# ScalarE clips the ternary weights by Sign, the last layer's parameters reach the tokens by DMA, and the engines' orders are redone

## The diff under test

The clip of the weights moves: GpSimd now only scales and rounds, and ScalarE applies Sign to the rounded number less the rounding constant and writes bfloat16; VectorE's subtraction is gone. The parameters are written as float32 into `a_mod` (in the first layer's weights), two of the six blocks get one added, a DMA stores them in a scratch in DRAM, and 32 DMAs (one for each sequence, 3 KB broadcast to 32 partitions) bring them into `dmod`. The three-way split, the 16 products, the 16 ScalarE copies and the one-hot matrix with its load are gone. The eight background slots of the spreading are gone, and all four order strings are new.

```diff
-SPREAD_FROM = 18 + len(CHAIN_AT)
-SPREAD_AT = spread(2 * TILES * HALVES, range(SPREAD_FROM, SPREAD_FROM + 8))
-SLOTS = SPREAD_FROM + 8
+SLOTS = 18 + len(CHAIN_AT)
...
-MERGES = {"PE": ("100b100100bb111001100000bbb11111001100100b00b011000001010011bb1110011bb000bb111000100001001bbbb10011"
...
+MERGES = {"PE": ("1110b0110000100bb1000001101b001110b01b1b0001b100100001011b11001000bbbb10110111100b00b100b11111000101"
...
-        pparts = w3c[0:3 * B, 4608 - OUT6:4608]
-        ptmp = w0[0:B, 6 * P:12 * P]
...
-        onehot = w0[0:3 * B, 0:NTOK // 2].bitcast(BF16)
+        a_mod = w0[0:B, 0:OUT6]
...
             sp.dma_start(rows[:], rows_in.broadcast_to([P, NROWS])).then_inc(S("rows_in"), 16)
+            sp.wait_ge(S("params_ready"), 1)
+            sp.dma_start(mods, a_mod).then_inc(S("mods_out"), 16)
+            sp.wait_ge(S("mods_out"), 16)
             for c in range(HALVES):
-                sp.wait_ge(S("gated", c), nth("gated", 1))
-            sp.dma_start(onehot, onehot_in).then_inc(S("onehot_in"), 16)
+                for q in range(SEQ):
+                    t, s = q // PER, q % PER
+                    sp.dma_start(dmod[c][T * s:T * (s + 1), t, :], mods[c * SEQ + q:c * SEQ + q + 1, :].broadcast_to([T, OUT6]))\
+                      .then_inc(S("dmod_in", c), 16)
...
                     nc.gpsimd.tensor_scalar(w3[:, at:at + n], w3[:, at:at + n], winv[:, w:w + 1], ROUND, ALU.mult, ALU.add)\
-                      .then_inc(S("w_scaled"), 1)
-                    pool.wait_ge(S("w_scaled"), i + 1)
-                    nc.gpsimd.tensor_scalar(w3[:, at:at + n], w3[:, at:at + n], ROUND + 1.0, ROUND - 1.0, ALU.min, ALU.max)\
                       .then_inc(S("w_rounded"), 1)
...
+                for i in CLIP_AT.get(slot, ()):
+                    _, at, n = PIECES[i]
+                    act.wait_ge(S("w_rounded"), i + 1)
+                    nc.scalar.activation(w3q[:, at:at + n], w3[:, at:at + n], ACT.Sign, bias=C("unround"))\
+                      .then_inc(S("w_ready"), 1)
...
-                for k in SPREAD_AT.get(slot, ()):
-                    c, t, part = k // (2 * TILES), k // 2 % TILES, k % 2
-                    act.wait_ge(S("dmod_ps"), k + 1)
-                    nc.scalar.activation(dmod[c][:, t, part * 384:(part + 1) * 384], psF[:, 0:384], ACT.Copy)\
-                      .then_inc(S("dmod_sb"), 1)
...
-                dst = (a_out if n in (0, 2) else a_y)[:, i * w:(i + 1) * w]
+                if n == 4 and i == 0:
+                    for half in range(HALVES):
+                        dve.wait_ge(S("gated", half), nth("gated", 1))
+                dst = (a_out if n in (0, 2) else a_mod if n == 4 else a_y)[:, i * w:(i + 1) * w]
...
-                for half in range(HALVES):
-                    dve.wait_ge(S("gated", half), nth("gated", 1))
                 for j in (1, 4):
-                    v = done(V.tensor_scalar(a_y[:, j * P:(j + 1) * P], a_y[:, j * P:(j + 1) * P], 1.0, None, ALU.add))
-                after(v)
-                v = done(V.tensor_copy(pparts[0:B, :], a_y[:, 0:OUT6]))
-                after(v)
-                v = done(V.tensor_tensor(ptmp, a_y[:, 0:OUT6], pparts[0:B, :], ALU.subtract))
-                after(v)
-                v = done(V.tensor_copy(pparts[B:2 * B, :], ptmp))
-                v = done(V.tensor_copy(a_q[:, :], ptmp))
-                after(v)
-                v = done(V.tensor_tensor(ptmp, ptmp, a_q[:, :], ALU.subtract))
-                after(v)
-                V.tensor_copy(pparts[2 * B:3 * B, :], ptmp).then_inc(S("params_ready"), 1)
+                    last = V.tensor_scalar(a_mod[:, j * P:(j + 1) * P], a_mod[:, j * P:(j + 1) * P], 1.0, None, ALU.add)
+                last.then_inc(S("params_ready"), 1)
...
-                for i in CLIP_AT.get(slot, ()):
-                    _, at, n = PIECES[i]
-                    dve.wait_ge(S("w_rounded"), i + 1)
-                    V.tensor_scalar(w3q[:, at:at + n], w3[:, at:at + n], ROUND, None, ALU.subtract).then_inc(S("w_ready"), 1)
...
-                        dve.wait_ge(S("dmod_sb"), 2 * TILES * (c + 1))
+                        dve.wait_ge(S("dmod_in", c), 16 * SEQ)
...
-                for k in SPREAD_AT.get(slot, ()):
-                    c, t, part = k // (2 * TILES), k // 2 % TILES, k % 2
-                    pe.wait_ge(S("params_ready"), 1)
-                    pe.wait_ge(S("onehot_in"), 16)
-                    if k:
-                        pe.wait_ge(S("dmod_sb"), k)
-                    tile = c * TILES + t
-                    mm(psF[:, 0:384], onehot[:, tile * P:(tile + 1) * P], pparts[:, part * 384:(part + 1) * 384],
-                       start=True, stop=True).then_inc(S("dmod_ps"), 1)
...
                     if k == 0:
-                        pe.wait_ge(S("dmod_sb"), 2 * TILES * HALVES)
+                        pe.wait_ge(S("chain_taken"), len(MULTIPLIED))
```

More of the change, by code:

```diff
@@ L112 @@
 W3_LOADS = 8
-def spread(n, slots):
-    return {s: range(n * k // len(slots), n * (k + 1) // len(slots)) for k, s in enumerate(slots)}
 def by_columns(slots):
@@ new lines @@
+MERGES = {"PE": ("1110b0110000100bb1000001101b001110b01b1b0001b100100001011b11001000bbbb10110111100b00b100b11111000101"
+                "11bbbb100b11000bb1000b010001bb1b111bb1bb0b0bb1110b0bbb001b0bb11100bb00110110b00100011001100010001001"
+                "1b01011010b1110111bb00110010011b110001101000000110011b0001110110111110011100000000000111000010b01101"
+                "1111111001000000111110111101111000010000001110001100001100011101111111111111100001101111110"),
+          "DVE": ("101b10000011100000bbbb00bbb11100000011100110100000bb111111000111000010b111bbbb01bb11110010b111011000"
+                "0bb0001111bb100b00b00b0011b110bb011bb0bb0b1bb011b0b11b0b01100b11bbbb0010101101010b000011100101000001"
+                "01100b0101110000bbb1111100011110bb111000000111111000110001111000000110111001000110011010000011111000"
+                "1011101001101111010000111110000110100011001100000010111100110110111010011111100100111111111"),
+          "ACT": ("111101000001bbb000000b0111101110000b0001b0b0000111111b01bb10011b00100bb0001111111111000b0bb11bbbbb11"
+                "11b000000bb0000110b0001111bbb1111bbbb00bbbb000000011101001111b11000000001110111100bb000b000011b0bbb1"
+                "1001110010111111111bb00b0011b11100001100011100000001bb1110111111100000000100100001101101000011101110"
+                "01000101101b1101110001001110010001000111110001010001010011101111001111101101110001111110111"),
+          "POOL": ("110100b000b10000001b110011111101bb01b1000100001100001100b000b110100011100b0b0bbb000100111111b1bbb1bb"
+                "0b11010000b111100bbbbb001bbb11111b000001bbbbb0b1011bbbbbb1110110b01b000111111000b1011000010000b00111"
+                "1010011000101001111001000101111001001100011111001b111b11010000010111111110b111110000100100000100b000"
+                "1010000000001110111101100000000000111111111100000b00011111111010011111010010111001111111111")}
@@ L270, in others_pv, with build @@
     return sum(step == "pv" and c != half for step, _, c in order[:order.index(("out", use, half))])
-def build(nc, x_in, cond_in, condT_in, w0_in, w1_in, w2_in, w3_in, cols_in, rows_in, arows_in, const_in, onehot_in, out):
+def build(nc, x_in, cond_in, condT_in, w0_in, w1_in, w2_in, w3_in, cols_in, rows_in, arows_in, const_in, mods, out):
     ctx = ExitStack()
@@ L1651 @@
     put("inv_n", np.tile(np.array([[1.0 / (r * c) for _, r, c in TERN]], f4), (P, 1)))
-    onehot = np.tile(np.repeat(np.eye(B, dtype=mb.dt.np(BF16)), T, axis=1), (3, 1))
     arrays = dict(x_in=a["x"].reshape(NTOK, P), cond_in=a["cond_1024"], condT_in=a["cond_1024"].T, w0_in=w0, w1_in=w1,
-                  w2_in=w2, w3_in=w3, cols_in=cols, rows_in=rows, arows_in=arows, const_in=const, onehot_in=onehot)
+                  w2_in=w2, w3_in=w3, cols_in=cols, rows_in=rows, arows_in=arows, const_in=const)
     arrays = {k: np.ascontiguousarray(v) for k, v in arrays.items()}
@@ L1659 @@
     out = nc.dram_tensor("out", (NTOK, P), mb.dt.from_np(np.dtype(f4)), kind="ExternalOutput").ap()
-    build(nc, out=out, **args)
+    mods = nc.dram_tensor("mods", (B, OUT6), mb.dt.from_np(np.dtype(f4)), kind="Internal").ap()
+    build(nc, mods=mods, out=out, **args)
     r = run_bass_kernel_spmd(nc, [arrays], core_ids=[0])
```

## The program it belongs to

```python
x = L0(x, cond)   # causal attention, 16 heads, and an MLP, modulated by cond
x = L1(x, cond)   # linear attention
x = L2(x, cond)   # attention and an MLP, modulated by cond
x = L3(x, cond)   # ternary (BitNet) layer with a gated scan

# L3
def _weight_quant(w):
    scale = 1.0 / jnp.clip(jnp.mean(jnp.abs(w)), 1e-05)
    return jnp.clip(jnp.round(w * scale), -1, 1) / scale
def _bitlinear(x, w, nw, b=None):
    xn = x * rsqrt(mean(square(x)) + 1e-08) * nw
    y = _act_quant(xn) @ _weight_quant(w).T
    return y if b is None else y + b

h = _bitlinear(silu(c), wa0, na0)                # the parameter chain: five small products
h = _hgrn_mlp(h, wa1, na1, wa2, na2)
h = _rmsnorm(_bitlinear(h, wa3, na3, ba3), wr, 1e-06)
params = _bitlinear(h, wa4, na4, ba4)            # 32 x 768, one row for each sequence
s_msa, sc_msa, g_msa, s_mlp, sc_mlp, g_mlp = jnp.split(params, 6, axis=1)
mx = _layernorm(x) * (1 + sc_msa[:, None, :]) + s_msa[:, None, :]
...                                              # products with wi, wf, wg, a scan, wo
x = x + g_msa[:, None, :] * attn_out
mlp_in = _layernorm(x) * (1 + sc_mlp[:, None, :]) + s_mlp[:, None, :]
x = x + g_mlp[:, None, :] * _hgrn_mlp(mlp_in, wm1, nm1, wm2, nm2)
```

## Baseline

| what | value |
|---|---|
| time, median of 3 | 300.97 us (300.6 to 303.07) |
| profiled execution: own time, span | 301.36 us, 299.6 us |
| PE, PEld busy | 195.4 us (65%), 113.3 us (38%) |
| DVE busy | 222.6 us (74%) |
| ACT busy | 145.5 us (49%) |
| POOL busy | 103.3 us (34%) |
| mean granted TensorE clock | 0.753 |

### Its profile

How to read it: one execution, slowest core, us unless ns; L and a number is a source line. 1 busy time by engine, 2 the same in 40 slices (tenths; PEclk the granted TensorE clock), 3 DMA queues, 4 the chain that set the end, 5 groups by cost and what they waited for, 6 DMA issues and landing times.

```text
span 299.6 us, 6799 instructions
## 1 busy us (share of the span) xinstructions
PE 195.4 (65%) x2665; PEld 113.3 (38%) x2667; DVE 222.6 (74%) x632; ACT 145.5 (49%) x331; POOL 103.3 (34%) x143
## 2 busy tenths in 40 slices
PE   0597898889893844576997477876455743337452
PEld 0464565444361733134563333422233521113241
DVE  4757534476789998799879789748785488886983
ACT  2048453776540120002563312465779865568872
POOL 8421000037687945344101141303330343242630
PEclk9999555799997565579898979999755555555957
DMA  7755572000001000000000000000000000000001
GB/s 232 323 162 165 161 190 70 0 2 0 0 6 27 0 4 2 0 0 5 2 4 2 0 2 1 1 0 0 0 2 0 1 0 1 0 0 0 21 0 53
DMA packets 4671, 10.79 MB, mean 36 GB/s; under 512 B 656, under 2 KB 2848, under 8 KB 4480
## 3 DMA queue, kind: packets, MB, share of 16 engines
q1 hardware_dynamic: 4320, 10.10, 10.8%
q10 hardware_dynamic: 288, 0.25, 0.3%
q0 software_dynamic: 32, 0.02, 0.0%
HBM read 9.84 MB, written 0.52 MB: 35 GB/s over the span
## 4 chain that ended last, share of the span: by engine, by line
DVE 32%; PE 16%; ACT 10%; issue 8%; POOL 7%; DVEq 0%; another core or an unknown queue 0%; POOLq 0%; ACTq 0%
DVE stats L837 3%; DVE w3q L1016 3%; ACT w L690 3%; DVE xn L849 2%; PE psA L1323 2%; POOL rstd L561 1%; DVE X L1158 1%; PE psB L1323 1%; DVE mx L1221 1%; PE psD L1316 1%; PE psF L1364 1%; DVE mv L840 1%; ACT kbd L761 1%; POOL rms L561 1%; DVE vbd L1272 1%
## 5 line engine op out<-in xcount | busy, mean ns | idle before, releaser
L559 POOL TENSOR_SCALAR veps<-mv 128x4 f32<-128x4 f32 x16 | 4.2, 260 | 80.3 <-DVE mv L840 80.3
L690 ACT ACTIVATE w<-vbd,const,afac 128x128 f32<-128x128 f32 x40 | 16.4, 494 | 7.5 <-DVE afac L1067 7.5
L569 POOL TENSOR_TENSOR xm<-xs,modB 128x512 f32<-128x512 f32 x10 | 11.4, 1141 | 23.7 <-DVE xs L1107 23.7
L1316 PE MATMUL psD<-const,pr 128*128 128x128 f32 x64 | 14.3, 371 | 6.9 <-ACT pr L806 6.9
L849 DVE TENSOR_SCALAR xn<-X,mv,rstd 128x128 f32<-128x128 f32 x40 | 15.5, 449 | 2.9 <-issue 2.3
L561 POOL TENSOR_TENSOR rstd<-veps,const 128x4 f32<-128x4 f32 x16 | 16.5, 1033 | 1.3
L1323 PE MATMUL psA<-const,xn 128*128 128x128 f32 x40 | 11.0, 374 | 8.4 <-DVE xn L849 8.4
L1316 PEld LDWEIGHTS psD<-const,pr 128*128 128x128 f32 x64 | 10.9, 192 | 11.7 <-ACT pr L806 9.5
L729 ACT ACTIVATE kbd<-psB,cols 128x512 f32<-128x512 f32 x8 | 5.5, 686 | 18.8 <-PE psB L1475 18.8
L1124 DVE TENSOR_REDUCE smax<-psD 128x16 f32<-128x512 f32 x8 | 5.5, 689 | 11.8 <-PE psA L1436 10.6
L715 ACT ACTIVATE pr<-sub 128x512 f32<-128x512 f32 x16 | 9.8, 626 | 9.1 <-DVE sub L1128 9.1
(11 more groups left out here) (283 smaller groups left out, 646.0 us busy)
## 6 DMA issues: line engine op xcount, KB each, us to landing
w<-w_in SPq DMA_DIRECT2D x8, 584.0 KB, 3.8
w<-w_in SPq DMA_DIRECT2D x1, 1152.0 KB, 9.8
w<-w_in SPq DMA_DIRECT2D x2, 384.0 KB, 6.4
w<-w_in SPq DMA_DIRECT2D x1, 768.0 KB, 7.1
rows<-rows_in SPq DMA_DIRECT2D x1, 768.0 KB, 8.7
X<-x_in SPq DMA_DIRECT2D x2, 256.0 KB, 4.5
out<-X SPq DMA_DIRECT2D x4, 128.0 KB, 1.9
arows<-arows_in SPq DMA_DIRECT2D x1, 504.0 KB, 7.5
```

The source lines that it names most:

```text
L569: nc.gpsimd.tensor_tensor(seqs(xm[c][:]), seqs(xs[c][:]), over_tokens(modB[:, m, :], c), ALU.add)\
L690: nc.scalar.activation(zr3[3 * c + slot][:, t * P:(t + 1) * P], z3[3 * c + slot][:, t * P:(t + 1) * P], ACT.Identity, bias=C("round"), sca ...
L1316: last = nc.tensor.transpose(bank[:, t * P:(t + 1) * P], src(t), ident)
```

## Forecast, written ahead of the run

VectorE was taken to bound the kernel while weights are rounded and the second layer runs (28.42 of 30 us busy). 301 - 7.5 - 6 = 287.5, with 1.5 us given back: 289 us, range 280 to 298.

## Timing with the edit

New time over old: 0.9619, so faster.

The kernel after takes 289.86 us (median of 4, 288.41 to 290.12), beside 300.79 us for the kernel before in the same runs: ratio 0.9619, 95% interval 0.9552 to 0.9687. The profiled execution took 289.96 us, its span is 288.2 us. The kernel before spreads from 294.1 to 305.3 us over all its executions, and a ratio given here compares fast executions alone (of 19 of the kernel before in the first set of experiments only 3 count as fast), so a ratio and the two medians beside it can differ by over a per cent.

The account below looks back on a forecast made before the run.

Parts of the forecast that it names:

- two terms that were too large: VectorE's 17 subtractions removed, 7.5 us, and the parameters' split, products and copies replaced by transfers, 6 us.
- The subtraction off VectorE: While weights are rounded and the second layer runs: removing 17 VectorE subtractions saves some 7.5 us, 5.4% of 140 us.
- Parameters by transfers: Ahead of the last layer: a store and 32 transfers replace split, products and copies, saving 6 of 10 us.
- the prediction's own next sentence: From 192.4 us, transfers give half 0 its parameters at about 204.5 (old use from about 205.4), half 1 at 214.5.
- The estimate of the transfers: Parameter transfers before the last layer: at the weights' load rate, 1.5 MB for a half take 10 us.
- The new orders: Whole kernel: 1.5 us given back for Signs ahead of other ScalarE work, new orders' waits and a lower granted clock.
- Weights ready earlier: Weight rounding: GpSimd loses its second pass, 12.4 of 26.0 us, so weights and the small chain behind are ready earlier.
- Strongest way to the slow side: 32 broadcasts at 768 KB in 8.7 us or worse: half 1's last layer 15 us late, near 306 us; slower 0.07.

## Looking back

### Why the prediction was right in its time and wrong in its sum

The prediction said 289 us (280 to 298), and 289.86 us was measured. That the time came out is luck: two terms that were too large (13.5 us together) made up for one that was missing, the gain of the new orders (7.6 us).

The main cause: the new orders bring most of the gain. The code alone, under the old orders, took 297.4 us against 302.4 (1.6% by the medians; ratio 0.991, interval 0.9855 to 0.9966); the same code with the new orders took 289.9, another 7.6 us (ratio to the kernel before 0.9619, 0.9552 to 0.9687). The code frees VectorE and GpSimd ahead of the last layer, and these orders use it: with the old clip put back into them the kernel took 310.0 us, slower than before the change, and with GpSimd's second pass alone put back 305.2. That the orders gain because of the freed engines, and not only because they are fitted to this code, is not shown: any work added to orders that were fitted without it may cost time.

1. *The subtraction off VectorE, counted as 7.5 us because it was 5.4% of the chain of waits and VectorE was busy 28.4 of 30 us there.* Wrong in size. With the Sign alone and the old orders the kernel took 300.5 us against 302.4, ratio 1.0093 (0.9999 to 1.0187): 1.9 us by the medians and no gain clear of the spread. A share of the chain is not what the line's removal gives. With both parts of the change under the old orders VectorE had 14.9 us less work between 80 us and the last layer's start, and its idle time there grew by 10.4 us: the steps behind the clip stand at fixed places, and the waits of two lines of VectorE for TensorE came to 13.9 us, where they were 4.7 before.

2. *Parameters by transfers, counted as 6 us of the 10 us that the split, products and copies stood on the chain.* Wrong in size, and at odds with the prediction's own next sentence, which had half 0's transfers land at 204.5 us where 205.4 was needed. From the complete parameters to half 0's first use, the old way took 13.5 us (192.0 to 205.5) and the transfers alone 11.4 us (191.3 to 202.7), 2.1 us less. As a time, transfers in place of the products brought the kernel with the Sign and the old orders from 300.5 to 297.4 us, so this term is 3.1 us, half of what was counted. The estimate of the transfers was on the safe side: 32 left the queue in 14.97 us, some 7.5 us for a half where 10 were estimated. They are hidden only where the parameters are early: in the kernel after they are complete at 182.3 and appear nowhere on the chain of waits; with both parts under the old orders the issue and landing of the transfers made up 6.5% of that chain from 75 to 215 us, some 9 us.

3. *The new orders, counted as a loss inside 1.5 us.* Wrong in sign; this is the step that fails most. They are the difference between 297.4 and 289.9 us, 7.6 us (7.3 us by the spans of the two profiled executions, 295.5 and 288.2). For the run with the old orders the slots of ScalarE's Signs were placed by hand, so a part of the 7.6 us may be that placing. In the trace, the small chain's first product is prepared at 89.5 us instead of 131.9, 7.3 us of VectorE's work move from behind the second layer to the stretch that the clip had left, and half 0 needs 71.2 us from the end of the second layer to the start of the last, where the same code under the old orders needs 80.7.

4. *Weights ready earlier, since GpSimd loses its second pass.* The fact was right in direction (the last Sign starts at 82.3 us, the last subtraction before at 116.5), but it had no term in the sum, and what it is worth hangs on the orders. Under the old ones the last Sign starts at 108.9 us, and the small chain's first product is prepared at 127.4 instead of 131.9. In the new ones it is the most costly piece that was tried. Put back into the kernel after with no order changed, that pass costs 15.4 us (305.2 us), more than its own 11.7 us of work; VectorE's 17 passes put back in the same way cost 7.6 us (297.5 us) for 9.4 us of work. With the pass ScalarE stands 12.1 us in front of its Signs, where it stood 2.1, and the layers' work behind them stands with it.

5. *Strongest way to the slow side: 32 small broadcasts on one queue as slow as the row broadcast, 306 us.* Did not come: each 96 KB landed in 2.2 us (median), one left each 0.47 us.

Open: which feature of the new orders matters, the early place of the small chain or the larger distance between the halves (half 1 leaves the second layer 20 us behind half 0 instead of 7). Two mixtures of old and new orders took 320.1 and 332.4 us with the same code, both far slower than either original, so how well an order fits its code is worth more than the change itself. For the same reason it is open how fast the old code would be in orders fitted to it anew. And the cost of the products inside orders made for them isn't known: with products put by hand into the new orders the kernel took 312.1 us, and half 0's first step of the last layer waited 6.4 us for the copies; how much of the loss is the products' and how much the places', no run tells. A part of the small gain under the old orders may also have gone to the clock: with the Sign alone TensorE's granted clock was 0.82 in the third layer where it was 0.90 before, and the same 947 matmuls took 62.4 us instead of 59.1; no run isolates this.

### What to carry to other kernels

When the engines' programs are fixed interleavings, removing work from the bound engine can leave mostly idle time (10.4 of 14.9 us here); price the new order as a term of its own, and look in the trace for what can move forward into the hole, here a background chain that had waited for the weights. A share of the chain of waits is no estimate of what a line's removal gives, and no ceiling either: VectorE's clip stood on it with 7.5 us and its removal gave at most some 2 us, while GpSimd's pass, put back into the kernel after, stood on it with 11.0 us (14.5% of the 76 us from 60 to 136) and cost 15.4. And an engine that isn't busy can still be the costly one: 12 us of GpSimd, at 31% busy, cost 15 us, and an in-order engine waited for it with other work behind.

### What the runs showed of the hardware

VectorE's tensor_scalar took longer where GpSimd worked at the same time. Four xn of one norm, from the window of 85 to 120 us, in the kernel before, with GpSimd rounding and clipping beside them, and their like in the kernel after, with the weights done at 82 us (busy us, mean ns):

```profile
L849 DVE TENSOR_SCALAR xn<-X,mv,rstd 128x128 f32<-128x128 f32 x4 | 3.4, 908 | 0.0
```

```profile
L842 DVE TENSOR_SCALAR xn<-X,mv,rstd 128x128 f32<-128x128 f32 x4 | 1.1, 342 | 0.3 <-POOL rstd L557 0.3
```

The kernel before, in order of time: VectorE's four xn, the GpSimd instructions over them, and the products that each take one xn (start, us).

```profile
93.32 3.39 DVE L849 TENSOR_SCALAR xn<-X,mv,rstd 128x128 f32<-128x128 f32 x4
...
92.80 0.91 POOL L582 TENSOR_SCALAR w<-w,winv 128x768 f32<-128x768 f32 x1
93.79 0.83 POOL L585 TENSOR_SCALAR w<-w 128x768 f32<-128x768 f32 x1
94.69 1.05 POOL L614 TENSOR_TENSOR kbd<-const,krec 128x512 f32<-128x512 f32 x1
95.72 0.91 POOL L582 TENSOR_SCALAR w<-w,winv 128x768 f32<-128x768 f32 x1
...
93.84 0.47 PE L1323 MATMUL psA<-const,xn 128*128 128x128 f32 x1 [2.90 <-DVE xn L849]
94.75 0.47 PE L1323 MATMUL psA<-const,xn 128*128 128x128 f32 x1 [0.43 <-DVE xn L849]
95.88 0.48 PE L1323 MATMUL psA<-const,xn 128*128 128x128 f32 x1 [0.66 <-DVE xn L849]
96.77 0.48 PE L1323 MATMUL psA<-const,xn 128*128 128x128 f32 x1 [0.41 <-DVE xn L849]
```

GpSimd's four instructions end at 93.71, 94.62, 95.74 and 96.63, and the product that waited for each xn starts 0.13, 0.13, 0.14 and 0.14 us behind: each xn is done when the GpSimd instruction beside it is, and they take 908 ns instead of 342 in the mean. The Trainium skill, page "SBUF — State Buffer", section "Who interferes with whom", says that VectorE's copy, cast and tensor_scalar can enter a mode with a second port pair, which VectorE shares with GpSimd, and that the later of the two then waits for the whole instruction of the other. The trace agrees with that. Over the kernel the same 40 xn took 15.5 us before and 12.1 us after, so about 3.4 us of VectorE's 19.0 us came from here, a term that the prediction did not have. It is the orders that bring it and not GpSimd's lighter load. The xn between 85 and 120 us, first with both parts of the change under the old orders, then in the kernel after with GpSimd's second pass put back:

```profile
L827 DVE TENSOR_SCALAR xn<-X,mv,rstd 128x128 f32<-128x128 f32 x4 | 3.2, 872 | 0.0
```

```profile
L845 DVE TENSOR_SCALAR xn<-X,mv,rstd 128x128 f32<-128x128 f32 x8 | 2.2, 343 | 6.5 <-issue 6.2 <-POOL rstd L557 0.3
```

Without the second pass, but in the old orders, the 40 xn took 16.6 us; with it, in the new orders, 11.8 us. What counts is whether an xn and a GpSimd instruction stand side by side.
